# One ring of five PSUM banks, in TensorE's order, for row maxima, scores, transposed maxima and outputs, in place of a ring of three and two fixed score banks

**Profiler page.** One profiled execution on the slowest core, in us unless ns is written; L12 is line 12 of the kernel. 1 busy time (PEld: TensorE's weight loads), 2 busy tenths in 40 slices (PEclk: granted clock), 3 DMA queues, 4 the chain that ended last, 5 costly groups with the idle time before them and its releaser, 6 DMA issues. The chain is left out here.

```text
span 572.2 us, 12777 instructions
## 1 busy us (share of the span) xinstructions
PE 527.4 (92%) x4556; PEld 368.0 (64%) x4556; DVE 455.5 (80%) x1495; ACT 310.5 (54%) x611; POOL 178.9 (31%) x354
## 2 busy tenths in 40 slices
PE   2788799999999999999999999999999988999996
PEld 0577675666676566667566766644545777878884
DVE  4667889889988988997988988776744798779754
ACT  6611567666666766765766766654856033314040
POOL 2160134422323522322443232222744361333200
PEclk9988799999999999999999999966969998999999
DMA  8727444773772946738367486387934442404021
GB/s 277 252 96 106 69 53 70 138 113 60 94 96 39 133 115 90 98 64 108 56 80 103 66 103 87 49 118 247 331 110 170 104 136 38 140 9 152 14 74 74
DMA packets 48340, 61.95 MB, mean 108 GB/s; under 512 B 8820, under 2 KB 24500, under 8 KB 48278
## 3 DMA queue, kind: packets, MB, share of 16 engines
q1 hardware_dynamic: 47510, 60.35, 52.6%
q0 software_dynamic: 768, 0.79, 0.4%
HBM read 26.91 MB, written 8.66 MB: 62 GB/s over the span
## 5 line engine op out<-in xcount | busy, mean ns | idle before, releaser
L668 DVE CUSTOM_DVE_ANT_0 bank<-bank,tri 128x512 f32<-128x512 f32 (+3 forms) x512 | 241.1, 512 | 42.1 <-PE bank L394 38.3
L618 ACT ACTIVATE PR<-bank 128x512 f32<-128x512 f32 (+1 forms) x384 | 192.1, 528 | 75.7 <-PE bank L410 72.0
L782 POOL TENSOR_SCALAR_AFFINE_SELECT PR<-PR 128x256 f32<-128x256 f32 x256 | 97.8, 417 | 273.5 <-ACT PR L618 273.5
L394 PE MATMUL bank<-KS,QS 48*128 48x512 f32 (+3 forms) x512 | 143.5, 342 | 7.5 <-DVE MB L668 3.8
L410 PE MATMUL bank<-QS,KS 50*128 50x512 f32 (+3 forms) x512 | 139.5, 359 | 3.9 <-ACT PR L618 3.6
L471 PE MATMUL bank<-HT,WQ 64*128 64x512 f32 (+1 forms) x372 | 110.0, 405 | 1.6 <-DVE HT L1534 1.5
L471 PE MATMUL bank<-HT,WK 64*128 64x512 f32 (+1 forms) x372 | 109.1, 403 | 0.0
L394 PEld LDWEIGHTS bank<-KS,QS 48*128 48x128 f32 x512 | 88.6, 192 | 28.3 <-issue 11.8
L410 PEld LDWEIGHTS bank<-QS,KS 50*128 50x128 f32 x512 | 82.8, 192 | 19.2 <-ACT PR L618 13.1
L450 PE MATMUL bank<-PR,V 128*17 128x512 f32 (+3 forms) x1024 | 87.6, 463 | 0.0
L668 DVE DVE_READ_ACCUMULATOR2_ANT MB<- 128x1 f32 x512 | 71.4, 139 | 0.0
(11 more groups left out here) (130 smaller groups left out, 554.7 us busy)
## 6 DMA issues: line engine op xcount, KB each, us to landing
QS<-QE SPq DMA_DIRECT2D x90, 128.0 KB, 4.4
KS<-KE SPq DMA_DIRECT2D x90, 128.0 KB, 6.6
ao_dram<-AO SPq DMA_DIRECT2D x16, 256.0 KB, 3.4
wm_late<-in_wmod SPq DMA_DIRECT2D x8, 512.0 KB, 5.5
AON<-ao_dram SPq DMA_DIRECT2D x4, 1024.0 KB, 8.2
X<-in_x SPq DMA_DIRECT2D x16, 256.0 KB, 5.8
out<-T SPq DMA_DIRECT2D x16, 256.0 KB, 2.0
XH<-in_x SPq DMA_DIRECT2D x3, 1024.0 KB, 7.3
```

The lines of the kernel that those rows point to most:

```text
L394: mm = nc.tensor.matmul(MX[ring_bank[entry]][:, off:off + n], QS[rows(h, 48), f, j, qb * 128:(qb + 1) * 128], KS[rows(h, 48), f, j, 0:n], ...
L618: nc.scalar.activation(PR[:, gi, 2 * h + jj, FILL_OFF[s]:FILL_OFF[s] + n], ST[h][:, 0:n], ACT.Exp, scale=HD ** -0.5).then_inc(s_ex[h], 1)
L668: last = nc.vector.tensor_tensor_reduce(out=bank_[:, off:off + n], in0=bank_[:, off:off + n], in1=tri[:, L - n:L], scale=1.0, scalar=NEG, ...
L782: last = nc.gpsimd.affine_select(out=part, in_=part, compare_op=ALU.is_ge, fill=0.0, base=0, pattern=[[0, 2], [1, 128]], channel_multiplie ...
```

**Starting point.**

- median of three runs: 572.34 us
- profiled execution, its own time: 574.38 us
- its span: 572.2 us
- PE busy: 527.4 us (92%)
- PEld (weight loads) busy: 368.0 us (64%)
- DVE busy: 455.5 us (80%)
- ACT busy: 310.5 us (54%)
- mean granted TensorE clock: 0.958

**Reference program.**

```python
# x: (4, 512, 512) float32; 32 heads of 16
h = _layernorm(x) * (1 + ca) + sa
q, k, v = (h @ W.T + b).reshape(b, l, 32, 16).transpose(0, 2, 1, 3)   # each
scores = einsum('bhqd,bhkd->bhqk', q, k) / sqrt(16)
scores = where(causal, scores, -inf)
att = softmax(scores)                      # needs the row maximum
out = einsum('bhqk,bhkd->bhqd', att, v)
x = x + ga * (out.reshape(b, l, d) @ Wo.T + bo)
h = _layernorm(x) * (1 + cb) + sb
x = x + gb * (h @ W_base.T + b_base + mixture_of_4_rank_8_experts(h))
```

**Patch.** All five banks form one ring, and every user of a bank takes the next one in the order in which TensorE issues them: maximum, score, maximum, score, with the transposed maxima after slots 1 and 7 and the transposed outputs after slots 3 and 9. A user waits for the entry that last had its bank, five entries back, whichever engine empties that one. The scores of the last unit and the last outputs and maxima keep fixed banks.

```diff
-RING = 3
+RING = 5
 def ring_order():
     ring = []
     for u in range(-1, NU):
         for k in range(SLOTS):
-            if u + 1 < NU:
-                ring += [("max", u + 1, k, h) for h in max_heads(k)]
+            for half in range(2):
+                if u + 1 < NU:
+                    ring.append(("max", u + 1, k, max_heads(k)[half]))
+                if u >= 0:
+                    ring.append(("score", u, k, score_heads(k)[half]))
+            if k in (1, 7) and u + k // 7 in range(NU):
+                ring.append(("rows", 2 * u + 1 + k // 7))
             if k in (3, 9) and u > 0:
                 ring.append(("out", 2 * u - 2 + k // 9))
     return ring + [("out", g) for g in (2 * NU - 2, 2 * NU - 1)]
 def ring_banks(ring):
     banks, before, last = {}, {}, {}
     for n, entry in enumerate(ring):
-        late = entry[0] == "out" and entry[1] > 2 * NU - 5
-        banks[entry] = RING - 1 if late else n % RING
+        if entry[0] == "score" and entry[1] == NU - 1:
+            banks[entry] = 3 + entry[3]
+        elif entry[0] == "rows" and entry[1] == 2 * NU - 1:
+            banks[entry] = 4
+        elif entry[0] == "out" and entry[1] > 2 * NU - 5:
+            banks[entry] = 2
+        else:
+            banks[entry] = n % RING
         before[entry] = last.get(banks[entry])
         last[banks[entry]] = entry
     return banks, before, last
...
-        MX, ST = [bank[0], bank[1], bank[5]], bank[2:4]
+        MX = [bank[0], bank[1], bank[5], bank[2], bank[3]]
...
             if entry and entry[0] == "max":
                 _, u, k, h = entry
                 eng.wait_ge(s_mxf[h], SLOTS * u + k + 1)
+            elif entry and entry[0] == "score":
+                _, u, k, h = entry
+                eng.wait_ge(s_ex[h], SLOTS * u + k + 1)
+            elif entry and entry[0] == "rows":
+                eng.wait_ge(s_mtd, entry[1] + 1)
             elif entry:
                 eng.wait_ge(s_od, entry[1] + 2)
...
         def pe_score_part(pe, b, o, k, h, part):
...
-                pe.wait_ge(s_ex[h], at(b, 48, 12 * o + k))
-                if h == 1 and k in (2, 8):
-                    pe.wait_ge(s_mtd, min(8 * b + 2 * o + (2 if k == 2 else 3), 2 * NU))
+                wait_emptied(pe, ring_before["score", 4 * b + o, k, h])
...
-            mm = nc.tensor.matmul(ST[h][:, off:off + n], KS[rows(h, 50), f, j, i * 128:(i + 1) * 128],
+            mm = nc.tensor.matmul(MX[ring_bank["score", 4 * b + o, k, h]][:, off:off + n], KS[rows(h, 50), f, j, i * 128:(i + 1) * 128],
                                   QS[rows(h, 50), f, j, 128 * i:L], start=True, stop=True)
...
         def pe_max_transpose(pe, b, e):
             pe.wait_ge(s_nm, at(b, 8, e + 1))
-            pe.wait_ge(s_ex[1], max(48 * b + 6 * e - 4, 0))
-            nc.tensor.transpose(ST[1][0:8 * QB, 0:128], NM[:, :, :, :].rearrange("p h a c -> p (h a c)").bitcast(F32),
+            entry = ("rows", 8 * b + e)
+            wait_emptied(pe, ring_before[entry])
+            nc.tensor.transpose(MX[ring_bank[entry]][0:8 * QB, 0:128], NM[:, :, :, :].rearrange("p h a c -> p (h a c)").bitcast(F32),
                                 ident[:, :]).then_inc(s_mtp, 1)
```

More of the change, by code:

```diff
@@ L608, in act_max_rows @@
             act.wait_ge(s_mrow[(e - 1) % 2], at(b, 128, 32 * ((e + 1) // 2)))
-            nc.scalar.activation(MT[:, :], ST[1][0:8 * QB, 0:128], ACT.Copy).then_inc(s_mtd, 1)
+            nc.scalar.activation(MT[:, :], MX[ring_bank["rows", 8 * b + e]][0:8 * QB, 0:128], ACT.Copy).then_inc(s_mtd, 1)
         def act_exp(act, b, o, k):
@@ L618, in act_exp @@
                 nc.scalar.activation(PR[:, gi, 2 * h + jj, FILL_OFF[s]:FILL_OFF[s] + n],
-                                     ST[h][:, 0:n], ACT.Exp, scale=HD ** -0.5).then_inc(s_ex[h], 1)
+                                     MX[ring_bank["score", 4 * b + o, k, h]][:, 0:n], ACT.Exp, scale=HD ** -0.5).then_inc(s_ex[h], 1)
         def act_out(act, b, g):
```

**Effect.** Change in run time: +1.7%.

The kernel with one ring of five took 580.62 us (577.61 to 585.22, four runs) against 571.63 us before (570.14 to 572.84): ratio 1.0171, 95% interval 1.0133 to 1.0208. It is slower, by 1.3 to 2.1%. Its profiled execution took 585.22 us with a span of 583.1 us, so the two profiles differ by 10.9 us where the medians differ by 9.0.

A forecast was written before the change was run, and what follows sets the result against it. TensorE was taken to set the pace, busy 24.03 of 25 us. From 572.3 us, -3 us net for ScalarE's and VectorE's waits and -1 us for the lead-in gave about 568.5 us, range 562 to 575 us.

The forecast's parts named there:

- which slack moves: In the shared ring of banks, ScalarE gains about half a slot of slack and VectorE loses nearly as much.
- ScalarE's side: TensorE's waits for exponentials, 14.6 us from 80 to 440 us: three quarters taken as gone, -11 us.
- The rule that it drew up: In the ring, maximum t waits for the exponential of score t-3, score t for the reduction of maximum t-2.
- VectorE's side: TensorE's waits for reductions, 7.2 us from 80 to 440 us: taken as doubled, +7 us.
- The net of both sides: ScalarE's -11 us against VectorE's +7 us, counted as -3 us because other waits fall into the same gaps.
- a tripling: Slow case: VectorE's waits before scores triple, +14 us against -11 us, about 575.5 us; slower by over 0.5%: chance 0.20.
- the work itself stays: TensorE's work is unchanged, so the most to be won is the time it stands waiting for banks.
- the lead-in: In the opening stage of maxima alone, five banks replace three; most of 2.4 us of waits should go, -1 us.

**Why the prediction was wrong.**

The forecast was 568.5 us, slightly faster, in a range of 562 to 575 us; the kernel took 580.62 us, 1.7% more than before.

- **Main cause of the outcome.** With one ring of five in the order maximum, score, maximum, score, a score takes the bank of the maximum two back and so waits until VectorE has reduced it, half a slot earlier than the next maximum would have. VectorE, busy 22.71 us of a 25 us stretch, is often not through, and the score is then held after its maximum has started, though the two could run at the same time. Swapping the two entries of a half slot within the ring of five, which makes the score wait for the maximum three back instead, brought the time back to 571.71 us (ratio 1.0013, 0.9988 to 1.0038). The kernel before with nothing but the wait for the maximum two back took 592.88 us (1.0379, 1.033 to 1.0428), and with the same wait for the maximum three back 571.08 us (1.0002, 0.9977 to 1.0027). Scores' waits for reductions were 21.5 us over the whole span with the change and none before.

- **Right: which slack moves, and ScalarE's side.** The forecast had ScalarE gain half a slot of slack and VectorE lose nearly as much, and ScalarE's waits shrink by 11 us. They fell from 14.6 to 5.4 us between 80 and 440 us, by 9.2. The rule that it drew up (a score waits for the maximum two back, a maximum for the score three back) holds for 16 of the 24 scores of a unit and 12 of its 24 maxima. The transposed maxima and outputs take places in the ring too, and in the two half slots behind each of them a maximum waits for the maximum two back and a score for the score two back. That this slack has a worth is hinted at by the pair with reductions cut to 128 columns: 562.87 us with the ring of five, 566.62 us without.

- **Wrong: the size of VectorE's side.** The forecast doubled VectorE's waits of 7.2 us (+7 us). They came to 20.6 us (+13.4 us), of which 18.0 us lie before scores. (The expected and the measured figures both count a wait twice where it is listed for a weight load and for its matmul.) The net of both sides is 13.4 - 9.2 = +4.2 us where the forecast had -4 and counted -3. The forecast did name a tripling as its strongest way to the slow side, with 575.5 us, and gave slower a chance of 0.20; the waits did nearly triple, and the time still lay beyond it. So the size of the waits is one step that failed, and taking the waits for the whole price is the other: the forecast held that the work itself stays and counted idle time alone, yet 7.6 of the 10.9 us between the two profiles are TensorE's busy time, 535.0 us against 527.4 us.

- **Missed: the broken pairs.** A maximum and a score run at the same time on two row groups when neither waits; the forecast had no term for losing that. In the sixth unit, at full clock, a score that used to start with its maximum starts 0.75 us after it, and PE's busy time in that unit rose from 22.37 to 23.41 us for the same work. The second unit of a batch, where VectorE has most besides the reductions, grew from 23.47 to 24.80 us and 24.82 us in two batches. The eleven units that ran at full clock in both profiles (all of the first thirteen but the first and the tenth) add up to 4.7 us. In the ten units that ran at full clock in every profile, scores started 1.0 us in all behind their maxima before, 11.4 us after, 1.3 us with the two entries swapped, 14.0 us with the added wait for the maximum two back and 2.3 us with the one three back; the units took 234.05, 237.45, 234.13, 239.33 and 233.87 us. With the entries swapped TensorE waits longer for reductions and exponentials than in the kernel after (41.5 us against 33.7, and 27.8 before), but mostly ahead of its pairs, and the kernel is as fast as before. No run parted the pairs without a wait, so this reading rests on these figures and not on a run of its own.

- **Missed: the clock.** The profiled execution before spent 48.1 us at the lower clock level (1.2 GHz), the one after 61.4 us, and the one with the wait alone 68.1 us. Units with the same work show the price: in the kernel after, 26.11 us with 6.8 us at the lower level against 24.82 us without, 0.19 us for each; in the kernel with the wait alone, 28.13 us with 10.2 us against 24.96 us, 0.31 us for each; with the entries swapped, 25.60 us with 3.4 us against 24.01 us, 0.47 us for each. At those rates 13.3 us more at the lower level are worth 2.5 to 6.2 us, an estimate. The runs' mean clocks go the same way: 0.954 over four runs after, against 0.962 over thirteen before and 0.939 over four with the wait alone. The Trainium skill (TensorE: Matmul & The Clock Gate, A second HAM failure mode: psum-queue depth-cycling) describes a kernel in which cycling through the PSUM banks leaves short idle times between groups of matmuls, and the clock goes down and up. The trace agrees as far as that TensorE waited longer for banks (33.7 us against 27.8) and its clock was lower for longer. The kernel with the entries swapped does not fit: it waited 41.5 us and spent 47.9 us at the lower level. What lowered the clock was not tried by itself and stays open.

- **Small: the lead-in.** Five banks in the stage of maxima alone were to bring 1 us, out of 2.4 us that weight loads of maxima waited for reductions outside 80 to 440 us. These waits stayed nearly whole, at 2.1 us. From the first maximum to the first score it took 59.8 - 34.6 = 25.2 us before and 58.5 - 33.6 = 24.9 us after; the rest of the earlier start comes from ahead of the first maximum, where the change does nothing.

- **Open.** The last unit, which has scores alone, took 28.89 us after against 27.55 us, both with 10.2 us at the lower level; why was not found. It is not the size of the reductions: with these cut to 128 columns the last unit still took 29.09 us with the ring of five against 27.52 us without (11.7 and 10.2 us at the lower level). By unit, the 10.9 us between the two profiles are 4.7 us in the eleven units at full clock, 7.8 us in the five that spent time at the lower level in either profile (1.3 us of it in the last), and -1.7 us ahead of the first and behind the last. How much of the 7.8 us is the clock and how much the parted pairs is not separated. The transposed maxima in the ring are not the cause: they are still there in the kernel of 571.71 us.

**What to carry to other kernels.**

When several consumers share one ring of buffers, write down for every producer step which entry it waits for and who empties that one: with an odd number of banks and two kinds of entries in turn each kind waits for the other's engine, and every further entry in the ring shifts that for the ones behind it. Give the long distance to the busier consumer; here the order of two lines in the ring decided between 571.7 and 580.6 us. Here the engine to protect was VectorE, 91% busy in a stretch of the kernel before, though the waits seen there named ScalarE for twice as many microseconds (14.6 against 7.2). And ask where a wait stands: with the entries swapped long waits ahead of pairs of matmuls went with no loss of time, while in the two slow kernels the waits lay between the two matmuls of a pair.

**What the runs showed of the hardware.**

A half slot of slack taken away (0.9 us on average, 22.44 us over 24 half slots) cost 21 us of 571.7 when nothing was given in return, while the same wait instruction one step further back cost nothing that can be measured (ratio 1.0002). The ten units at full clock grew by 5.3 us of that in the profiled execution, with PE's idle time the same (4.50 us against 4.61). It also spent 20 us more at the lower level, though TensorE's busy share of the span was 92% in both; a unit with 10.2 us at that level took 3.2 us longer than its like without.
